# Merged transfers in the attention of a transformer layer with a mixture of experts: stacks by band, four fp16 parts, maxima of two bands

## Chip, cores, metric

One core of one Trainium2 chip. The metric is the device time of one execution in microseconds. The kernel before ran three times: 640.68, 644.3 and 655.09 us, median 644.3.

## What is computed

The input is 16 sequences of 256 tokens with 128 features. One layer follows, with 16 heads of 8 features and 8 experts (512 hidden) beside a shared one:

```python
q, k, v = x @ Wq.T + bq, x @ Wk.T + bk, x @ Wv.T + bv        # 16 heads of 8
attn = softmax(q @ k.T / sqrt(8)) * head_mask
x = layernorm(x + (attn @ v) @ Wo.T + bo)
shared = gelu(x @ Wfc_s + bfc_s) @ Wproj_s + bproj_s
gate = top 2 of softmax(x @ Wr), their sum made 1
x = layernorm(x + shared + sum_e gate_e * (gelu(x @ Wfc[e] + bfc[e]) @ Wproj[e] + bproj[e]))
```

Everything is float32, and the scores are formed by fp16 parts: q and k are split in a high and a low fp16 part each.

## The kernel before

The attention is one program for the five engines, the experts follow behind it. The attention goes by batches (sequences) in 20 steps. In step t several batches are in work, each at another stage: batch t+1 ("ahead") is projected to q and k, batch t ("new") is laid into the stacks, batch t-1 ("now") has its scores formed and their row maxima taken, batch t-2 ("late") has its shifted scores formed, exponentiated and multiplied with v, batch t-3 ("last") is transposed and normalised, batch t-4 ("gone") projected and given its residual and layer norm. All orders are written out by hand; each engine runs its list in program order and waits on semaphores.

*Stacks.* The 128 partitions are four bands of 32; a band holds four heads. The rows of a band are three terms of 8 rows (q_high, q_high, q_low against k_high, k_low, k_high), so that one matmul over 24 rows gives a score with nearly float32 precision, and below them two rows with the fp16 parts of the negative row maximum, in the k stack two rows of the constant 256. The first scores use 24 rows (`scores`, L571), VectorE takes their maxima (`largest`, L454), and the shifted scores use 26 rows (`shifted_scores`, L587), so that they come out with the maximum subtracted.

*How q and k get there.* ScalarE puts q and k of a batch into `qk` (L372). GpSimd splits them (`split_qk`, L306 and L308). SP sends the parts to rows in DRAM (`send_rows`, four DMAs: L242, L243, L245, L246) and fetches them back, band by band, q and k apart (`load_stacks`, four DMAs for a half of the heads: L230, L231).

*How the maxima get there.* For each half of the heads GpSimd scales and splits them (`split_max`, L294 to L298), TensorE transposes them (`turn_max`, L612), ScalarE copies them (`evacuate_max`, L365), and SP moves them with a DMA for each of two parts and two bands (`load_max`, four DMAs, L220):

```python
for part in range(MAX_PARTS):
    for k in range(BANDS // 2):
        row = (half * (BANDS // 2) + k) * BAND + TERM_ROWS + part
        of = (part * (BANDS // 2) + k) * rows
        sp.dma_start(q_stack[row:row + 1, b.par].rearrange("o g (t q) -> o (g t) q", t=TILES),
                     max_t[of:of + rows, half, :]).then_inc(max_in[half], 16)
```

*TensorE's step.* Eight pairs of heads. Each pair has four matmuls of scores (now) interleaved with four of shifted scores (late), and behind them a piece of other work: projections, a quarter of probabilities times v (`quad`, L605), transposes, or blank matmuls of a zero tile (`keep_clock`, L554). Ahead of the first and the fifth pair `wait_for_shifted` waits for the maxima of the half (`max_in`). The first maxima of batch `now` are transposed behind the sixth pair (needed at the first pair of the next step), the second ones behind the second pair of the next step (needed at the fifth). Two buffers in a ring stand between TensorE and ScalarE's exponentials (L359).

*SP's step,* in order: second maxima of `late`, x^T, x, first half of the stacks of `new`, first maxima of `now`, `send_rows` of `ahead`, second half of the stacks, and then, in some steps, loads for the experts: weights (L837, L838) or 780 KB of empty rows written to the slots in DRAM (L841).

*GpSimd's step:* `split_max(late, 1)`, `make_x1(gone)`, `add_bias(last)` (L317, which waits for x), `split_max(now, 0)`, `split_qk(ahead)`.

Of the kernel before, what the change touches and what calls it, by code (L numbers as in the profile page):

```python
# [7 lines left out]
F16 = mybir.dt.float16  # L8
# [4 lines left out]
P = 128  # L13
D = 128
HEADS = 16
# [59 lines left out]
def build_attention(nc, a):  # L75

    ctx = ExitStack()
    with ctx:
        def sb(name, shape, dt=F32):
            return ctx.enter_context(nc.sbuf_tensor(name, shape, dt))  # L80
# [5 lines left out]
            return ctx.enter_context(nc.semaphore(name))  # L86


        q_rows = nc.dram_tensor("q_rows", [2, TERM_ROWS, HEADS, SEQ], F16, kind="Internal").ap()
        k_rows = nc.dram_tensor("k_rows", [2, TERM_ROWS, HEADS, SEQ], F16, kind="Internal").ap()  # L90


        wq = sb("wq", [D, D])
# [21 lines left out]
        z = sb("z", [P, TILES, D])  # L115
        qk = sb("qk", [D, 2, SEQ])
        qk_parts = sb("qk_parts", [D, 2, 2, 2, SEQ], F16)
        q_stack = sb("q_stack", [P, 2, IN_BAND, SEQ], F16)
        k_stack = sb("k_stack", [P, 2, IN_BAND, SEQ], F16)
        v_aug = sb("v_aug", [P, 2, TILES, HEADS, 32])  # L120
        row_max = sb("row_max", [P, HEADS, TILES])
        max_scaled = sb("max_scaled", [P, 2, HALF * TILES])
# [26 lines left out]
        def filled(key):  # L149
            return place[key] + 1  # L150
# [43 lines left out]
        @block.sync  # L194
        def _(sp):
            def load_xt(b):
                if b.n >= 3:
                    sp.wait_ge(v_projected, b.n - 2)
                sp.dma_start(x_t[:, b.n % 3], a["x_t"][:, b.n * SEQ:(b.n + 1) * SEQ]).then_inc(xt_in[b.n % 3], 16)

            load_xt(Batch(0))
            for tile, name in ((wq, "wq_t"), (wk, "wk_t"), (bq, "bq"), (bk, "bk")):
                sp.dma_start(tile[:], a[name]).then_inc(qk_weights_in, 16)
            load_xt(Batch(1))
            for tile, name in ((bv, "bv"), (wo, "wo_t"), (wv, "wv_t")):
                sp.dma_start(tile[:], a[name]).then_inc(weights_in, 16)
            sp.dma_start(mask_col[:], a["mask"].unsqueeze(1).to_broadcast([HEADS, DH])).then_inc(weights_in, 16)
            sp.dma_start(bo_row[:], a["bo"].partition_broadcast(P)).then_inc(bcast_in, 16)

            sp.wait_ge(k_cleared, 1)  # L210

            def load_max(b, half):

                sp.wait_ge(max_evacuated, 2 * b.n + half + 1)
                rows = IN_BAND * TILES
                for part in range(MAX_PARTS):
                    for k in range(BANDS // 2):
                        row = (half * (BANDS // 2) + k) * BAND + TERM_ROWS + part
                        of = (part * (BANDS // 2) + k) * rows
                        sp.dma_start(q_stack[row:row + 1, b.par].rearrange("o g (t q) -> o (g t) q", t=TILES),  # L220
                                     max_t[of:of + rows, half, :]).then_inc(max_in[half], 16)

            def load_stacks(b, half):
                if b.n >= 2:

                    sp.wait_ge(ring_filled, filled(("pair", b.n - 2, (half + 1) * PAIRS // 2 - 1)))
                for band in range(half * (BANDS // 2), (half + 1) * (BANDS // 2)):
                    rows = slice(band * BAND, band * BAND + TERM_ROWS)
                    heads = slice(band * IN_BAND, (band + 1) * IN_BAND)
                    sp.dma_start(q_stack[rows, b.par], q_rows[b.par, :, heads]).then_inc(stacks_in[b.par][half], 16)  # L230
                    sp.dma_start(k_stack[rows, b.par], k_rows[b.par, :, heads]).then_inc(stacks_in[b.par][half], 16)  # L231

            def send_rows(b):

                q_to = q_rows[b.par].rearrange("(r d) h t -> (d h) r t", r=TERMS)
                k_to = k_rows[b.par].rearrange("(r d) h t -> (d h) r t", r=TERMS)
                q_part, k_part = qk_parts[:, b.par, 0], qk_parts[:, b.par, 1]
                if b.n >= 2:
                    for half in range(2):
                        sp.wait_ge(stacks_in[b.par][half], 64 * b.half)  # L240
                sp.wait_ge(qk_split, 2 * b.n + 1)
                sp.dma_start(q_to[:, 0:1], q_part[:, 0:1]).then_inc(rows_out[b.par], 16)  # L242
                sp.dma_start(k_to[:, 2:3], k_part[:, 0:1]).then_inc(rows_out[b.par], 16)  # L243
                sp.wait_ge(qk_split, 2 * b.n + 2)
                sp.dma_start(q_to[:, 1:3], q_part[:, 0:2]).then_inc(rows_out[b.par], 16)  # L245
                sp.dma_start(k_to[:, 0:2], k_part[:, 0:2]).then_inc(rows_out[b.par], 16)  # L246

            send_rows(Batch(0))

            def step(t):  # L250
                further, ahead, new, now, late, last = (Batch(t - back) for back in range(-2, 4))
                if late.exists():
                    load_max(late, 1)
                if further.exists():
                    load_xt(further)
                if last.exists():
                    if last.n >= 2:
                        sp.wait_ge(xb_made, last.n - 1)
                    sp.dma_start(x_in[:, last.par], a["x"][last.n * SEQ:(last.n + 1) * SEQ, :].rearrange("(t p) d -> p t d", p=P))\
                      .then_inc(x_loaded[last.par], 16)  # L260
                if new.exists():
                    sp.wait_ge(rows_out[new.par], 64 * (new.half + 1))
                    load_stacks(new, 0)
                if now.exists():
                    load_max(now, 0)
                if ahead.exists():
                    send_rows(ahead)
                if new.exists():
                    load_stacks(new, 1)
                load_for_moe(sp, a, t // 2, t % 2)  # L270

            run_steps(step)

        @block.gpsimd
        def _(pool):
# [24 lines left out]
            def split_qk(b):  # L300

                parts = qk_parts[:, b.par]
                pool.wait_ge(ring_emptied, emptied(("k", b.n)))
                if b.n >= 2:
                    pool.wait_ge(rows_out[b.par], 64 * b.half)
                nc.gpsimd.tensor_scalar(parts[:, :, 0], qk[:], 1.0, 1.0, ALU.mult, ALU.mult).then_inc(qk_split, 1)  # L306
                pool.wait_ge(qk_split, 2 * b.n + 1)
                nc.gpsimd.tensor_tensor(parts[:, :, 1], qk[:], parts[:, :, 0], ALU.subtract).then_inc(qk_split, 1)  # L308
# [27 lines left out]
            def step(t):  # L336
                ahead, new, now, late, last, gone = (Batch(t - back) for back in range(-1, 5))
                if late.exists():
                    split_max(late, 1)
                if gone.exists():  # L340
                    make_x1(gone)
                if last.exists():
                    add_bias(last)
                if now.exists():
                    split_max(now, 0)
                if ahead.exists():
                    split_qk(ahead)

            run_steps(step)

        @block.scalar
        def _(act):
# [8 lines left out]
            def evacuate_max(b, half):  # L361
                act.wait_ge(max_turned, 2 * b.n + half + 1)
                if b.n >= 1:
                    act.wait_ge(max_in[half], 64 * b.n)
                nc.scalar.activation(max_t[:, half], turned_max, ACT.Copy).then_inc(max_evacuated, 1)  # L365

            def evacuate(which, b, bias):
# [66 lines left out]
        def _(dve):  # L434

            nc.vector.memset(blank[:], 0.0).then_inc(blank_made, 1)
            nc.vector.memset(k_stack[:], MAX_UNIT).then_inc(k_cleared, 1)
            nc.vector.memset(v_aug[:], 0.0).then_inc(bv_made, 1)
            dve.wait_ge(bv_made, 1)
            for s in range(2):  # L440
# [91 lines left out]
        def _(pe):  # L532
# [16 lines left out]
            def keep_clock(times):  # L549

                if begun[0] >= 2:
                    pe.wait_ge(ring_emptied, begun[0] - 1)
                for _ in range(times):
                    nc.tensor.matmul(ring_ps[:, begun[0] % 2, 1].rearrange("p t q -> p (t q)"), blank[:, 0:P], blank[:],  # L554
                                     start=True, stop=True)
# [6 lines left out]
            def wait_for_scores(b, h):  # L562

                if h % HALF == 0:
                    pe.wait_ge(stacks_in[b.par][h // HALF], 64 * (b.half + 1))
                if b.n >= 1 or h >= 2:
                    pe.wait_ge(max_done, HEADS * b.n + h - 1)

# [7 lines left out]
            def wait_for_shifted(b, n):  # L576

                p = n // 2
                if n % HALF == 0:
                    pe.wait_ge(max_in[n // HALF], 64 * (b.n + 1))  # L580
                if n % 2 == 0:
                    begin(("pair", b.n, p))

# [1090 lines left out]
```

## Time and profile before

| | |
|---|---|
| runs | 640.68, 644.3, 655.09 us |
| profiled execution | 645.69 us, of which the span 643.9 |
| mean granted clock of TensorE | 0.808 |
| attention | from 0 to some 332 us |
| TensorE busy | 464.4 us (72%) |
| VectorE, ScalarE, GpSimd busy | 396.3, 297.7, 284.9 us |

Lines such as L571 are lines of the kernel before. A clock of 1.00 is 2.4 GHz, of 0.50 is 1.2 GHz. PE is TensorE, DVE VectorE, ACT ScalarE, POOL GpSimd, SPq SP's issuing of DMAs. A row of the timeline has start, duration, engine, line, operation and what it writes and reads; in brackets stands how long the engine had been idle before it, and what ended that.

### The profile page before, as it was taken

What the parts mean: (1) busy time and instruction counts of PE and PEld (TensorE: products, weight loads), DVE (VectorE), ACT (ScalarE), POOL (GpSimd) and SP (SyncE); (2) the same over time, 40 slices, a digit from 0 to 9 for tenths busy, and PEclk for the clock granted to TensorE, in tenths of its full rate; (3) what the DMA queues carried; (4) which work ended last, traced back from release to release, by engine and by line L of the source; (5) the groups of instructions that cost most, each with busy time, mean ns of one, the idle gap of its engine ahead of it and who ended that gap; (6) DMA issues with size and microseconds to landing.
All of it is one profiled execution on the core that took longest, in us unless ns stands there. A gap on an engine that the chain in (4) does not pass through costs nothing. (4 is left out here: it accounts for less than half of the span.)

```text
span 643.9 us, 14396 instructions
## 1 busy us (share of the span) xinstructions
PE 464.4 (72%) x5143; PEld 307.3 (48%) x5143; DVE 396.3 (62%) x856; ACT 297.7 (46%) x519; POOL 284.9 (44%) x398
## 2 busy tenths in 40 slices
PE   5887887989879887789792099930059999999000
PEld 2333444444434444344352089920049999998000
DVE  3655776666757656545665767720039999998066
ACT  1155665655646655444521477720024554554025
POOL 5211343332333332222215178877305666666366
PEclk9988899778978869755866599975579999999555
DMA  3212234242333433232204011111192111111093
GB/s 82 62 54 69 69 100 117 73 116 69 96 86 98 116 101 90 64 97 80 76 10 120 22 47 44 44 46 54 36 294 55 39 45 44 35 39 43 2 283 109
DMA packets 72393, 50.31 MB, mean 78 GB/s; under 512 B 9450, under 2 KB 64884, under 8 KB 72324
## 3 DMA queue, kind: packets, MB, share of 16 engines
q1 hardware_dynamic: 67780, 40.92, 23.2%
q0 software_dynamic: 4544, 8.47, 4.1%
q8 instruction: 44, 0.72, 0.5%
q14 instruction: 25, 0.20, 0.1%
HBM read 24.96 MB, written 22.95 MB: 74 GB/s over the span
## 5 line engine op out<-in xcount | busy, mean ns | idle before, releaser
L454 DVE TENSOR_REDUCE row_max<-s_ps 128x2 f32<-128x512 f32 x256 | 165.5, 685 | 111.0 <-PE s_ps L571 109.7
L359 ACT ACTIVATE probs<-ring_ps 128x1024 f32<-128x1024 f32 x128 | 130.9, 1023 | 115.8 <-PE ring_ps L587 115.8
L571 PE MATMUL s_ps<-k_stack,q_stack 24*128 24x256 f16 x512 | 95.0, 310 | 39.6 <-DMA q_stack<-max_t 36.7
L1452 ACT ACTIVATE hid_r<-h_ps_r,bias 128x256 f32<-128x256 f32 x156 | 61.2, 475 | 108.1 <-PE h_ps_r L977 108.0
L1380 POOL DMA_INDIRECT results<-gated,dest x78 | 78.9, 1012 | 65.3 <-DVE gated L1481 52.2
L587 PE MATMUL ring_ps<-q_stack,k_stack 26*128 26x256 f16 x512 | 96.0, 314 | 3.6 <-DMA q_stack<-max_t 3.6
L571 PEld LDWEIGHTS s_ps<-k_stack,q_stack 24*128 24x128 f16 x512 | 40.2, 101 | 105.4 <-DMA q_stack<-max_t 46.1
L605 PE MATMUL av_ps<-probs,v_aug 128*32 128x256 f32 x1024 | 88.6, 476 | 0.0
L961 POOL DMA_INDIRECT slots<-rows,slot_at x64 | 70.9, 1107 | 32.4 <-issue 18.9
L989 PE MATMUL y_ps_r<-w,hid_r 128*128 x312 | 58.2, 220 | 0.0
L990 PE MATMUL y_ps_r<-w,hid_r 128*128 x312 | 57.9, 219 | 0.0
L988 PE MATMUL y_ps_r<-w,hid_r 128*128 x312 | 57.6, 220 | 0.0
L1406 PE MATMUL t_ps<-ident_h,w_or_slots 128*128 128x128 f16 x156 | 15.7, 225 | 46.1 <-DMA w_or_slots<-slots 46.1
L1492 DVE SCALAR_TENSOR_TENSOR hid_r<-hid_r 128x1024 f16<-128x1024 f32 x39 | 47.8, 1225 | 1.3
L605 PEld LDWEIGHTS av_ps<-probs,v_aug 128*32 128x32 f32 x1024 | 31.1, 128 | 36.6 <-issue 26.7
L975 PE MATMUL h_ps_r<-rows,w 128*128 128x256 f16 x156 | 43.1, 276 | 3.3 <-DVE rows L1471 3.3
L587 PEld LDWEIGHTS ring_ps<-q_stack,k_stack 26*128 26x128 f16 x512 | 41.1, 103 | 7.2 <-DMA q_stack<-max_t 4.3
L976 PE MATMUL h_ps_r<-rows,w 128*128 128x256 f16 x156 | 43.1, 276 | 0.0
L977 PE MATMUL h_ps_r<-rows,w 128*128 128x256 f16 x156 | 43.1, 276 | 0.0
L294 POOL TENSOR_SCALAR max_scaled<-row_max 128x16 f32<-128x16 f32 x32 | 6.6, 205 | 79.9 <-DVE row_max L454 78.7
L317 POOL TENSOR_TENSOR xb<-x_in,out_bias 128x256 f32<-128x256 f32 x16 | 12.0, 752 | 60.7 <-DMA x_in<-in_x 60.7
L554 PE MATMUL ring_ps<-blank 128*128 128x512 f16 x109 | 37.1, 447 | 0.5 <-ACT probs L359 0.5
(172 smaller groups left out, 1030.9 us busy)
## 6 DMA issues: line engine op xcount, KB each, us to landing
slots<-empty_row SPq DMA_DIRECT2D x6, 780.0 KB, 5.6
expert<-results SPq DMA_DIRECT2D x16, 256.0 KB, 5.0
w_or_slots<-slots SPq DMA_DIRECT2D x3, 1040.0 KB, 12.6
q_stack<-q_rows SPq DMA_DIRECT2D x64, 48.0 KB
k_stack<-k_rows SPq DMA_DIRECT2D x64, 48.0 KB
w_or_slots<-in_w_fc SPq DMA_DIRECT2D x9, 256.0 KB, 2.8
w_or_slots<-in_w_proj SPq DMA_DIRECT2D x9, 256.0 KB, 3.3
x_t<-in_x_t SPq DMA_DIRECT2D x16, 128.0 KB, 2.3
```

The costliest lines, as they stand in the source:

```text
L359: nc.scalar.activation(probs[:, n % PROBS], ring(key), ACT.Exp, scale=SCORE_SCALE).then_inc(ring_emptied, 1)
L454: nc.vector.tensor_reduce(row_max[:, h], s1_ps[:, h % 2], AX_X, ALU.max, negate=True).then_inc(max_done, 1)
L571: mm = nc.tensor.matmul(s1_ps[:, h % 2, t], band_of(q_stack, b, h, TERM_ROWS)[:, t * P:(t + 1) * P], band_of(k_stack, b, h, TERM_ROWS), st ...
L587: mm = nc.tensor.matmul(ring(("pair", b.n, p))[:, n % 2, t], band_of(k_stack, b, h, rows)[:, t * P:(t + 1) * P], band_of(q_stack, b, h, ro ...
L605: mm = nc.tensor.matmul(av_ps[32 * j:32 * j + 32, r], v_aug[:, b.par, t, s * HALF + r * 4 + j], probs[:, (PAIRS * b.n + 2 * n + j // 2) % ...
L961: nc.gpsimd.indirect_dma_start(out=a["slots"][:, :], out_offset=bass.IndirectOffsetOnAxis(ap=slot_at[:, k, t:t + 1], axis=0), in_=rows[:, ...
L988: nc.tensor.matmul(y_ps, h_hi[:, units], one_of(w16[:, 0], e, lo, hi), start=False, stop=False)
L989: nc.tensor.matmul(y_ps, h_hi[:, units], one_of(w16[:, 1], e, lo, hi), start=False, stop=False)
L990: mm = nc.tensor.matmul(y_ps, h_lo[:, units], one_of(w16[:, 0], e, lo, hi), start=False, stop=(c == CHUNKS - 1))
L1380: nc.gpsimd.indirect_dma_start(out=a["results"][:, :], out_offset=bass.IndirectOffsetOnAxis(ap=dest[:, t.buf, half:half + 1], axis=0), in_ ...
L1452: act_ = nc.scalar.activation(hid[:, t.buf % 2, cols], h_ps[:, t.buf % 2, cols], ACT.Gelu_apprx_tanh, scale=1.0 / UNIT, bias=bias[:, t.buf ...
L1492: nc.vector.scalar_tensor_tensor(out=hid16[:, t.buf, 1], in0=hid[:, t.buf % 2], scalar=X_UNIT, in1=hid16[:, t.buf, 0], op0=ALU.mult, op1=A ...
```

## The change

q and k get one tensor in DRAM (`qk_rows`, with six terms) and one tile (`qk_stack`, in which q and k of a batch lie beside each other in a partition). A band's q and k rows come with one DMA instead of two (two for a half instead of four), the parts go out with two instead of four, and the maxima of two bands come with one DMA whose destination is two partitions 32 apart (two for a half instead of four). GpSimd's `add_bias` moves behind both splits. Fourteen blank matmuls stand ahead of the wait for the first maxima of the first batch. The counts on the semaphores follow.

```diff
@@ -86,8 +86,7 @@
             return ctx.enter_context(nc.semaphore(name))
 
 
-        q_rows = nc.dram_tensor("q_rows", [2, TERM_ROWS, HEADS, SEQ], F16, kind="Internal").ap()
-        k_rows = nc.dram_tensor("k_rows", [2, TERM_ROWS, HEADS, SEQ], F16, kind="Internal").ap()
+        qk_rows = nc.dram_tensor("qk_rows", [2, 2 * TERMS, DH, HEADS, SEQ], F16, kind="Internal").ap()
 
 
         wq = sb("wq", [D, D])
@@ -115,8 +114,8 @@
         z = sb("z", [P, TILES, D])
         qk = sb("qk", [D, 2, SEQ])
         qk_parts = sb("qk_parts", [D, 2, 2, 2, SEQ], F16)
-        q_stack = sb("q_stack", [P, 2, IN_BAND, SEQ], F16)
-        k_stack = sb("k_stack", [P, 2, IN_BAND, SEQ], F16)
+        qk_stack = sb("qk_stack", [P, 2, 2, IN_BAND, SEQ], F16)
+        q_stack, k_stack = qk_stack[:, :, 0], qk_stack[:, :, 1]
         v_aug = sb("v_aug", [P, 2, TILES, HEADS, 32])
         row_max = sb("row_max", [P, HEADS, TILES])
         max_scaled = sb("max_scaled", [P, 2, HALF * TILES])
@@ -212,38 +211,32 @@
             def load_max(b, half):
 
                 sp.wait_ge(max_evacuated, 2 * b.n + half + 1)
-                rows = IN_BAND * TILES
+                rows = BANDS // 2 * IN_BAND * TILES
                 for part in range(MAX_PARTS):
-                    for k in range(BANDS // 2):
-                        row = (half * (BANDS // 2) + k) * BAND + TERM_ROWS + part
-                        of = (part * (BANDS // 2) + k) * rows
-                        sp.dma_start(q_stack[row:row + 1, b.par].rearrange("o g (t q) -> o (g t) q", t=TILES),
-                                     max_t[of:of + rows, half, :]).then_inc(max_in[half], 16)
+                    row = half * (BANDS // 2) * BAND + TERM_ROWS + part
+                    sp.dma_start(q_stack[row:row + BAND + 1:BAND, b.par].rearrange("k g (t q) -> k (g t) q", t=TILES),
+                                 max_t[part * rows:(part + 1) * rows, half, :]).then_inc(max_in[half], 16)
 
             def load_stacks(b, half):
                 if b.n >= 2:
 
                     sp.wait_ge(ring_filled, filled(("pair", b.n - 2, (half + 1) * PAIRS // 2 - 1)))
+                terms = qk_rows[b.par].rearrange("(i r) d h t -> (r d) i h t", i=2)
                 for band in range(half * (BANDS // 2), (half + 1) * (BANDS // 2)):
                     rows = slice(band * BAND, band * BAND + TERM_ROWS)
                     heads = slice(band * IN_BAND, (band + 1) * IN_BAND)
-                    sp.dma_start(q_stack[rows, b.par], q_rows[b.par, :, heads]).then_inc(stacks_in[b.par][half], 16)
-                    sp.dma_start(k_stack[rows, b.par], k_rows[b.par, :, heads]).then_inc(stacks_in[b.par][half], 16)
+                    sp.dma_start(qk_stack[rows, b.par], terms[:, :, heads]).then_inc(stacks_in[b.par][half], 16)
 
             def send_rows(b):
 
-                q_to = q_rows[b.par].rearrange("(r d) h t -> (d h) r t", r=TERMS)
-                k_to = k_rows[b.par].rearrange("(r d) h t -> (d h) r t", r=TERMS)
-                q_part, k_part = qk_parts[:, b.par, 0], qk_parts[:, b.par, 1]
+                parts, rows = qk_parts[:, b.par], qk_rows[b.par].rearrange("s d h t -> (d h) s t")
                 if b.n >= 2:
                     for half in range(2):
-                        sp.wait_ge(stacks_in[b.par][half], 64 * b.half)
+                        sp.wait_ge(stacks_in[b.par][half], 32 * b.half)
                 sp.wait_ge(qk_split, 2 * b.n + 1)
-                sp.dma_start(q_to[:, 0:1], q_part[:, 0:1]).then_inc(rows_out[b.par], 16)
-                sp.dma_start(k_to[:, 2:3], k_part[:, 0:1]).then_inc(rows_out[b.par], 16)
+                sp.dma_start(rows[:, 0:2 * TERMS:2 * TERMS - 1], parts[:, :, 0]).then_inc(rows_out[b.par], 16)
                 sp.wait_ge(qk_split, 2 * b.n + 2)
-                sp.dma_start(q_to[:, 1:3], q_part[:, 0:2]).then_inc(rows_out[b.par], 16)
-                sp.dma_start(k_to[:, 0:2], k_part[:, 0:2]).then_inc(rows_out[b.par], 16)
+                sp.dma_start(rows[:, 1:2 * TERMS - 1], parts.rearrange("p s i t -> p (s i) t")).then_inc(rows_out[b.par], 16)
 
             send_rows(Batch(0))
 
@@ -259,7 +252,7 @@
                     sp.dma_start(x_in[:, last.par], a["x"][last.n * SEQ:(last.n + 1) * SEQ, :].rearrange("(t p) d -> p t d", p=P))\
                       .then_inc(x_loaded[last.par], 16)
                 if new.exists():
-                    sp.wait_ge(rows_out[new.par], 64 * (new.half + 1))
+                    sp.wait_ge(rows_out[new.par], 32 * (new.half + 1))
                     load_stacks(new, 0)
                 if now.exists():
                     load_max(now, 0)
@@ -302,7 +295,7 @@
                 parts = qk_parts[:, b.par]
                 pool.wait_ge(ring_emptied, emptied(("k", b.n)))
                 if b.n >= 2:
-                    pool.wait_ge(rows_out[b.par], 64 * b.half)
+                    pool.wait_ge(rows_out[b.par], 32 * b.half)
                 nc.gpsimd.tensor_scalar(parts[:, :, 0], qk[:], 1.0, 1.0, ALU.mult, ALU.mult).then_inc(qk_split, 1)
                 pool.wait_ge(qk_split, 2 * b.n + 1)
                 nc.gpsimd.tensor_tensor(parts[:, :, 1], qk[:], parts[:, :, 0], ALU.subtract).then_inc(qk_split, 1)
@@ -339,12 +332,12 @@
                     split_max(late, 1)
                 if gone.exists():
                     make_x1(gone)
-                if last.exists():
-                    add_bias(last)
                 if now.exists():
                     split_max(now, 0)
                 if ahead.exists():
                     split_qk(ahead)
+                if last.exists():
+                    add_bias(last)
 
             run_steps(step)
 
@@ -361,7 +354,7 @@
             def evacuate_max(b, half):
                 act.wait_ge(max_turned, 2 * b.n + half + 1)
                 if b.n >= 1:
-                    act.wait_ge(max_in[half], 64 * b.n)
+                    act.wait_ge(max_in[half], 32 * b.n)
                 nc.scalar.activation(max_t[:, half], turned_max, ACT.Copy).then_inc(max_evacuated, 1)
 
             def evacuate(which, b, bias):
@@ -434,7 +427,7 @@
         def _(dve):
 
             nc.vector.memset(blank[:], 0.0).then_inc(blank_made, 1)
-            nc.vector.memset(k_stack[:], MAX_UNIT).then_inc(k_cleared, 1)
+            nc.vector.memset(k_stack, MAX_UNIT).then_inc(k_cleared, 1)
             nc.vector.memset(v_aug[:], 0.0).then_inc(bv_made, 1)
             dve.wait_ge(bv_made, 1)
             for s in range(2):
@@ -562,7 +555,7 @@
             def wait_for_scores(b, h):
 
                 if h % HALF == 0:
-                    pe.wait_ge(stacks_in[b.par][h // HALF], 64 * (b.half + 1))
+                    pe.wait_ge(stacks_in[b.par][h // HALF], 32 * (b.half + 1))
                 if b.n >= 1 or h >= 2:
                     pe.wait_ge(max_done, HEADS * b.n + h - 1)
 
@@ -576,8 +569,10 @@
             def wait_for_shifted(b, n):
 
                 p = n // 2
+                if b.n == 0 and n == 0:
+                    keep_clock(14)
                 if n % HALF == 0:
-                    pe.wait_ge(max_in[n // HALF], 64 * (b.n + 1))
+                    pe.wait_ge(max_in[n // HALF], 32 * (b.n + 1))
                 if n % 2 == 0:
                     begin(("pair", b.n, p))
 
```

## Rows read from the trace of the kernel before

**Rows 1.** The page: TensorE's busy tenths in 40 slices of 16.1 us, and its clock.
```profile
PE   5887887989879887789792099930059999999000
...
PEclk9988899778978869755866599975579999999555
```

**Rows 2.** Waits (us in total, times, longest), and one line by operation.
```profile
POOL xb L317 <- DMA x_in<-in_x: 60.7, 15, 12.6
PE s_ps L571 <- DMA q_stack<-max_t: 36.7, 25, 4.0
...
PE ring_ps L587 <- DMA q_stack<-max_t: 3.6, 2, 2.6
...
L612 PE MATMUL misc_ps<-ident,max_parts 128*32 128x128 f16 x32 | 7.8, 244 | 2.2 <-POOL max_parts L298 2.0
```

**Rows 3.** Timeline of the first maxima of a batch, 152 to 170 us.
```profile
152.82 0.22 PE L612 MATMUL misc_ps<-ident,max_parts 128*32 128x128 f16 x1
...
153.11 0.27 ACT L365 ACTIVATE max_t<-misc_ps 32x128 f16<-32x128 f16 x1
...
153.40 2.70 SPq L220 DMA_DIRECT2D q_stack<-max_t  x4
...
157.23 0.28 PE L571 MATMUL s_ps<-k_stack,q_stack 24*128 24x256 f16 x1 [1.03 <-DMA q_stack<-max_t]
...
169.02 0.27 ACT L365 ACTIVATE max_t<-misc_ps 32x128 f16<-32x128 f16 x1 [0.43 <-PE misc_ps L612]
```

**Rows 4.** Timeline of SP and TensorE, 176 to 184 us; DMA issues by line.
```profile
176.79 0.38 SPq L841 DMA_DIRECT2D slots<-empty_row  x1
177.22 3.58 SPq L220 DMA_DIRECT2D q_stack<-max_t  x4
...
183.28 0.39 PE L571 MATMUL s_ps<-k_stack,q_stack 24*128 24x256 f16 x1 [3.17 <-DMA q_stack<-max_t]
...
slots<-empty_row SPq DMA_DIRECT2D x6, 780.0 KB, 5.6
```

**Rows 5.** Issues by tile (ns shortest, median, longest), landings, a large issue.
```profile
L220 SPq DMA_DIRECT2D q_stack<-max_t x128: 634/635/1393, 27.9 to 317.7; - x128
...
L230 SPq DMA_DIRECT2D q_stack<-q_rows x64: 295/368/632, 12.0 to 291.5; - x64
...
L246 SPq DMA_DIRECT2D k_rows<-qk_parts x16: 469/469/478, 10.0 to 269.6; - x16
...
DMA to landing us min/median/max: 1.5/1.9/2.9
...
345.24 0.71 SPq L1080 DMA_DIRECT2D rows<-rows  x1
```

**Rows 6.** Windows: us, busy PE, PEld, DVE, ACT, POOL, clock, DMA share, GB/s.
```profile
33.40:312.50 279.10, 239.61 (x2280) 118.29 (x2281) 175.82 (x333) 158.00 (x234) 84.59 (x182) 0.81 0.31 86
...
52.40:55.60 3.20, 3.20 (x20) 1.50 (x22) 1.91 (x4) 1.91 (x3) 0.00 (x0) 0.50 0.35 100
...
318.40:332.00 13.60, 12.54 (x85) 6.33 (x86) 8.02 (x15) 4.48 (x5) 1.14 (x1) 0.50 0.20 59
```

**Rows 7.** Timeline of ScalarE, first maxima of the last two batches.
```profile
286.82 0.27 ACT L365 ACTIVATE max_t<-misc_ps 32x128 f16<-32x128 f16 x1 [0.89 <-PE misc_ps L612]
...
308.39 0.27 ACT L365 ACTIVATE max_t<-misc_ps 32x128 f16<-32x128 f16 x1 [0.88 <-PE misc_ps L612]
```

**Rows 8.** A window with only loads of maxima.
```profile
58.00:58.50 0.50, 0.50 (x10) 0.25 (x9) 0.17 (x2) 0.42 (x3) 0.00 (x0) 1.00 0.03 4
```

**Rows 9.** Timeline of SP and TensorE, 27 to 34 us.
```profile
27.85 2.84 SPq L220 DMA_DIRECT2D q_stack<-max_t  x4
...
28.00 0.60 PE L554 MATMUL ring_ps<-blank 128*128 128x512 f16 x2
...
29.55 0.82 PE L554 MATMUL ring_ps<-blank 128*128 128x512 f16 x3
...
33.42 0.39 PE L571 MATMUL s_ps<-k_stack,q_stack 24*128 24x256 f16 x1 [3.05 <-DMA q_stack<-max_t]
```


## The prediction, made before the changed kernel was run

> **What bounds the kernel now.** I read the page first: its 40 slices show that the first 332 us, the attention, are TensorE's (eight or nine tenths busy) and that the granted clock there is not steady; the experts behind it are touched by no line of the diff, so I leave them at their time [rows 1]. Then the table of waits: in the attention TensorE waits for one thing, the row maxima that a DMA brings into the query stack, 36.7 + 3.6 us in 25 + 2 stalls [rows 2]. In the timeline these stalls are two in a step, ahead of its first and of its fifth pair. Sixteen are small (0.19 to 1.12 us, 13.7 us in all, such as the 1.03 at 157.23), eleven are larger (1.66 to 4.01 us, 26.5 in all) [rows 3, 4].
>
> The timeline gives the chain of a small one [rows 3]: the transpose of the maxima at 152.82, ScalarE's copy at 153.11, SP from 153.40 with four issues in 2.70 us (0.635 each and a gap of 0.05 [rows 5]), so the last at 155.47; the scores go on at 157.23, 1.75 us after that issue. TensorE had run out of other work 1.03 us before.
>
> The second thing is the clock. The windows have 0.81 as its mean from 33.4 to 312.5 and 0.50 from 318.4 to 332: at two levels, 1.00 (2.4 GHz) and 0.50 (1.2 GHz), that is 106 + 13.6 = 120 us at the lower one [rows 6]. What it costs: from the copy of one batch's first maxima to the next one's is 15.91 us at 2.4 GHz (153.11 to 169.02), less its two stalls of 1.03 and 1.12 that is 13.8; at 1.2 GHz, and without a stall, it is 21.57 (286.82 to 308.39) [rows 3, 7]. So a microsecond at 1.2 GHz costs 1 - 13.8/21.57 = 0.36 us, and 120 of them 43 us. Following the windows through the stage I find twelve falls, the first in the 3.05 us stall before 33.4, the last in the 2.58 us one before 319.5; ten fall during or just after one of the eleven larger stalls, only two after one of the sixteen small ones. The two costs are one: long stalls, then a slow clock.
>
> **The change, part by part.** *Maxima, 4 transfers to 2.* Two issues fewer, 2 x 0.685 = 1.37 us earlier. The trace has no such transfer. An issue from SBUF into SBUF costs 0.635 us (2 KB) to 0.71 (2 MB) [rows 5], so I take 0.64; 1.37 each, twice as much, would be the other end and undo the gain. Landing: each transfer now fills two stack rows from sixteen packets of 256 bytes. In a half microsecond with nothing but such loads, sixteen engines were busy 3% for 4 GB/s, that is 2 KB or eight packets in 0.24 us of engine time, 30 ns each [rows 8]. If all ran beside each other nothing is added, if one engine had all, 0.48 us; I take eight in a line, 0.24, the middle. That leaves a shift of 1.13 us (0.9 to 1.37).
> The Trainium skill, DMA: Bandwidth & Descriptors, section "Why a DMA increments its semaphore by 16 and not by 1", speaks against the merge here: a transfer is spread over the largest number of engines, up to 16, that divides the slowest dimension of both sides. The new destination has two rows, so it would run on two engines where one of eight source rows could use eight. No run shown so far has this; by it the eight in a line are what happens, and if it does not hold the sum is 2.4 us better.
>
> Against the small stalls 1.13 us is enough: all sixteen go, 13.7 us. What is late next there is TensorE itself: between transpose and need lie 3.4 us of its own work (152.82 to 156.20), the chain shrinks from 4.41 to 3.28.
> Five of the larger ones (1.88, 3.17, 1.95, 4.01, 2.25) have a cause of their own: SP issues the 780 KB of empty slots straight ahead of the second maxima of a step (176.79 and 177.22); they need 5.6 us to land, and the maxima come in behind them [rows 4]. Here the whole queue counts. From the load of a batch's first maxima to the empty slots SP has four loads, four sends, four stack loads. Half of each go: 1.37 + 0.95 (sends of 0.37 to 0.47) + 0.8 (stacks of 0.36) = 3.1 us earlier [rows 5], against a TensorE that is 1.0 earlier for the small stall it lost: 2.1, less 0.24, 1.86 each, 9.3 in all. The other five (2.44, 1.66, 1.68, 1.81, 2.58) give 1.13 each, 5.65. Stalls together: 28.7 us. The last load of the attention is among these.
>
> *Blanks.* Fourteen stand where the first stall is (3.05 us at 33.42). Three blanks take 0.82 us, two 0.60, so 0.22 each more [rows 9]: 3.1 us and 0.2 to begin, from 30.37 to 33.6: what the maxima would have given (32.3) they take back, 0.2 us late. A blank at 1.2 GHz would be 0.43 and the row 6 us, 2.8 lost once; but TensorE is at 2.4 GHz there.
>
> *GpSimd's order.* The bias addition waits for its input, 60.7 us in 15 waits [rows 2], and held up the splits behind it. TensorE paid little: 2.0 us waiting for split maxima [rows 2], which go. Behind the bias addition now stands only the next step's split, needed half a step later; its sum is wanted by VectorE most of a step later. I price that at nothing; if this cover were gone it would cost the 0.75 us of the addition a step, 11 us.
>
> *Stacks and sends.* The bytes are the same, issue and landing (1.5 to 2.9 us [rows 5]) are off TensorE's path, which waits for no stack in a step: nothing. SP waits for more of these steps (for scores read), with nothing urgent behind.
>
> *Clock.* Four falls stood in stalls that keep over 1 us (2.44, 3.17, 4.01, 2.58 less their shifts: 1.3, 1.3, 2.2, 1.5): those four, the first at 52.4 and the last at 318.4, lasted 3.2 + 6.8 + 6.8 + 13.6 = 30 us [rows 6], and I keep them. The other 90 us at 0.36 are 32.2. As small stalls led to a fall twice, I give one more fall of average length back, 120/12 x 0.36 = 3.6: 28.6 us.
>
> Sum: 28.7 + 28.6 + 2.0 - 0.2 = 59.1 us off the profiled execution's 645.7 (643.9 span and 1.8 around it): 586.6. The median of the runs shown, 644.3, lies 1.4 below that execution: **585 us**.
>
> **Rivals.** *The clock comes up altogether.* With no fall left 15 steps take 15 x 13.8 = 207 where they took 280.8 (from the copy 0.29 us ahead of SP's load at 27.85 to 308.39 [rows 7, 9]), 73.8 off, and the end 4.9 + 2.6: 644.3 - 81 = 563. For it: over the sixth and seventh slice (80 to 113 us) the clock held at nine tenths or more through stalls near 1 us [rows 1]. Against: the empty slots still collide. 0.15.
> *The clock gives nothing back.* Stalls go, falls come as before: 644.3 - 30.9 = 613 us. For it: two falls behind small stalls, and the low stretch over the slices from 274 to 306, in which TensorE was busy 8 and 7 tenths [rows 1], so work alone does not raise it. 0.20.
> *The merged loads don't land earlier* (issue doubled, or packets in a line behind other traffic): the stalls and the falls stay, the GpSimd and SP terms remain, 640. Against: nothing in the trace issues as slowly as a rule (0.71 at most, with single outliers to 1.4). 0.06.
> *Slower, by landing.* The same load with its packets on few engines, queued behind the stack transfers now issued closer to it: it is slower from the point where landing takes more than 1.75 + 1.37 = 3.1 us. At 4.1, 27 loads x 1.0 = 27 us longer: 671. The rule of the skill above is what would cause it. Against: the trace's loads beside other traffic land within 2.4 us of the last issue as a rule, at worst in the 3.4 from 30.05 to 33.42 [rows 9]. 0.03.
> Main forecast 0.56, 572 to 600.
>
> **How the numbers follow.** Runs shown spread from 640.7 to 655.1, so some 2% is what can be told from no change: 631.4 is the border. The main case, the full clock and the stalls alone (0.91 together) are under it: faster 0.91; the fourth 0.06 is the same; slower 0.03. The range takes in the first two and nearly all of the third: 562 to 619.
>
> **What would show it.** Right: waits for maxima from 40 us to about 12, small ones gone, two issues of about 0.64 a load; landing within 2.0 us of the second; mean clock of the attention above 0.90 and steps of 14 us; no fall before 40 us. Wrong, step by step: an issue of 1 us or more (shift); 1 us stalls that stay with early issues (landing); stalls gone but the clock at 0.8 (clock, then 613); stalls of the empty slots unchanged (queue); VectorE or ScalarE waits in TensorE's place, which would show as steps over 14.5 us at 2.4 GHz.

## The result, and the profile after the change

The changed kernel takes **571.45 us** (median of 10 runs, 569.35 to 577.99), the kernel before beside it 644.92 (10 runs, 636.49 to 655.09): a ratio of 0.891, with an interval of 0.886 to 0.895. Medians here and below are of all runs; ratios and their intervals are of the fast runs alone, which leaves out executions more than 1.5% above the fastest of their kernel. The forecast was 585 us with a range of 562 to 619. The profiled execution took 570.43 us, 75.3 less than the one of before.

The page of the kernel after, first its span, TensorE's tenths in 40 slices (of 14.2 us now), its clock and the packets:

```profile
span 568.6 us, 14264 instructions
...
PE   5999999999999997995229995001899999996000
...
PEclk9999999999999996799559999555999999999555
...
DMA packets 70215, 50.29 MB, mean 88 GB/s; under 512 B 7274, under 2 KB 62708, under 8 KB 70148
```

Where before showed sevens and eights through the attention and a clock that went down in most slices [rows 1], TensorE is now at nine tenths for fourteen slices in a row and the clock stays up for fifteen. The windows say it in numbers (us, then the busy time of PE, PEld, DVE, ACT and POOL, the clock, DMA share, GB/s):

```profile
31.00:250.00 219.00, 207.88 (x2341) 106.69 (x2340) 177.23 (x343) 162.19 (x241) 86.94 (x187) 0.96 0.41 111
34.60:217.50 182.90, 173.50 (x2020) 90.08 (x2020) 154.44 (x298) 139.96 (x210) 78.38 (x167) 1.00 0.44 121
216.40:233.60 17.20, 16.69 (x126) 7.40 (x128) 8.70 (x17) 6.80 (x9) 1.74 (x6) 0.50 0.25 69
```

The clock of the attention is 0.96 (0.81 before [rows 6]), and in this execution one of the twelve falls is left: 17.2 us at 1.2 GHz, from 216.4. The waits (us in total, times, longest):

```profile
POOL max_scaled L287 <- DVE row_max L447: 86.3, 32, 9.4
...
PE s_ps L564 <- DMA qk_stack<-max_t: 3.8, 3, 3.2
...
POOL xb L310 <- DMA x_in<-in_x: 3.6, 2, 2.4
```

TensorE's 40.3 us of waiting for maxima [rows 2] are 4.8: 3.8 by this table and 1.0 ahead of the last load, which the table puts down to the ring between TensorE and ScalarE, but the row at 248.74 below to the maxima. GpSimd waits 3.6 us for x instead of 60.7; its largest wait is now for VectorE's row maxima, which are what it works on. The timeline has the chain of the last load of maxima in the attention (the second half of the last batch), as [rows 3] had it for the first half of an earlier batch:

```profile
246.19 0.27 ACT L358 ACTIVATE max_t<-misc_ps 32x128 f16<-32x128 f16 x1
...
246.49 1.04 SPq L217 DMA_DIRECT2D qk_stack<-max_t  x2
...
248.74 0.33 PEld L582 LDWEIGHTS ring_ps<-qk_stack 26*128 26x128 f16 x4 [1.27 <-DMA qk_stack<-max_t]
```

The tile's own list of issues (ns shortest, median, longest) gives 506 ns for one:

```profile
L217 SPq DMA_DIRECT2D qk_stack<-max_t x64: 495/506/1095, 25.5 to 247.0; - x64
```

Two issues in 1.04 us put the start of the last at 246.49 + 1.04 - 0.51 = 247.02, 0.53 behind the first, where it was 2.07 behind it. From there to the use are 1.72 us, before 1.75: the landing did not grow. So the maxima come 1.5 us earlier after their copy. A step without a stall at 2.4 GHz is 13.6 us, from copy to copy:

```profile
81.86 0.27 ACT L358 ACTIVATE max_t<-misc_ps 32x128 f16<-32x128 f16 x1
...
95.48 0.27 ACT L358 ACTIVATE max_t<-misc_ps 32x128 f16<-32x128 f16 x1
```

The one long stall that is left has SP's queue ahead of it:

```profile
208.43 0.36 SPq L832 DMA_DIRECT2D w_or_slots<-in_w_fc  x1
208.83 0.43 SPq L833 DMA_DIRECT2D w_or_slots<-in_w_proj  x1
209.31 0.43 SPq L836 DMA_DIRECT2D slots<-empty_row  x1
...
210.99 1.64 SPq L217 DMA_DIRECT2D qk_stack<-max_t  x2
...
216.91 0.39 PE L564 MATMUL s_ps<-qk_stack 24*128 24x256 f16 x1 [3.19 <-DMA qk_stack<-max_t]
```

Weights for the experts go out ahead of the 780 KB of empty slots here, so these are issued only 1.68 us ahead of the second maxima. In five other steps they now go out 3.4 us ahead of them, and TensorE stops for it in one of the five only, for 0.26 us:

```profile
139.72 0.38 SPq L836 DMA_DIRECT2D slots<-empty_row  x1
...
142.83 0.27 ACT L358 ACTIVATE max_t<-misc_ps 32x128 f16<-32x128 f16 x1
143.12 1.05 SPq L217 DMA_DIRECT2D qk_stack<-max_t  x2
```

Before it was 0.43 us in [rows 4], and 0.4 to 1.3 us in the five steps with a long stall behind the slots. Now all five have the same distance (from 85.27 against 88.66 to 194.19 against 197.59).

**Where the 75.3 us went.** The fifteen steps from the first copy to the last took 280.8 us [rows 7, 9] and take 215.1 (25.22 to 240.28): 65.8 off. The end, with its last stall and its low clock, is 7.2 shorter, the start 2.3. The start is not the change's: its length differs between executions, and in another one of the changed kernel (`after_again` below) the first copy stands at 27.78, later than before (27.56). By cause, as an estimate with the prediction's 0.36: 40.3 - 4.8 = 35.5 us of stalls, of which the new blanks take 3.0 back (below); 103 us fewer at 1.2 GHz at 0.36 each, 37; GpSimd's late splits, 2.0; the start, 2.3. These make 73.8.

### The profile page after: what moved, and what is told of

It is laid out like the page before. It is cut to its first block and busy times, and to the rows that moved or that the text cites. A ratio compares the mean times of both kernels' runs of the same rounds, so it can differ in the third digit from the quotient of the medians.

```text
span 568.6 us, 14264 instructions
## 1 busy us (share of the span) xinstructions
PE 423.9 (75%) x5157; PEld 291.6 (51%) x5157; DVE 394.0 (69%) x856; ACT 296.4 (52%) x519; POOL 285.5 (50%) x398
## 2 busy tenths in 40 slices
DMA packets 70215, 50.29 MB, mean 88 GB/s; under 512 B 7274, under 2 KB 62708, under 8 KB 70148
## 5 line engine op out<-in xcount | busy, mean ns | idle before, releaser
L564 PE MATMUL s_ps<-qk_stack 24*128 24x256 f16 x512 | 85.1, 277 | 10.0 <-DMA qk_stack<-max_t 3.8
L582 PE MATMUL ring_ps<-qk_stack 26*128 26x256 f16 x512 | 84.6, 277 | 1.0 <-ACT probs L352 1.0
L600 PE MATMUL av_ps<-probs,v_aug 128*32 128x256 f32 x1024 | 72.0, 401 | 0.0
L564 PEld LDWEIGHTS s_ps<-qk_stack 24*128 24x128 f16 x512 | 34.8, 94 | 69.7 <-issue 36.4
L600 PEld LDWEIGHTS av_ps<-probs,v_aug 128*32 128x32 f32 x1024 | 27.4, 112 | 26.3 <-issue 10.6
L1462 DVE COPY bias<-b_units 128x4 f32 x39 | 7.1, 183 | 47.5 <-issue 47.5
L1484 DVE TENSOR_SCALAR hid_r<-hid_r 128x1024 f16<-128x1024 f32 x39 | 27.1, 694 | 14.7 <-ACT hid_r L1447 14.7
L582 PEld LDWEIGHTS ring_ps<-qk_stack 26*128 26x128 f16 x512 | 34.9, 94 | 3.3 <-issue 1.5
```

What stands on the lines that cost most here:

```text
L564: mm = nc.tensor.matmul(s1_ps[:, h % 2, t], band_of(q_stack, b, h, TERM_ROWS)[:, t * P:(t + 1) * P], band_of(k_stack, b, h, TERM_ROWS), st ...
L582: mm = nc.tensor.matmul(ring(("pair", b.n, p))[:, n % 2, t], band_of(k_stack, b, h, rows)[:, t * P:(t + 1) * P], band_of(q_stack, b, h, ro ...
L600: mm = nc.tensor.matmul(av_ps[32 * j:32 * j + 32, r], v_aug[:, b.par, t, s * HALF + r * 4 + j], probs[:, (PAIRS * b.n + 2 * n + j // 2) % ...
```

## The experiments

**The four parts of the change, taken out one at a time.** Theory: the time is that of the maxima, which the shorter loads bring earlier; the clock follows the stalls. Rivals: the merged stacks and sends do it through SP's queue; GpSimd's order does; the blanks hold the clock.

Maxima again as four transfers, the rest as after:

```diff
-                rows = BANDS // 2 * IN_BAND * TILES
+                rows = IN_BAND * TILES
                 for part in range(MAX_PARTS):
...
+                    for k in range(BANDS // 2):
+                        row = (half * (BANDS // 2) + k) * BAND + TERM_ROWS + part
...
```

> The changed kernel (571.5 us) with the maxima back to four transfers a load, the rest of the change kept. Theory (two issues fewer take the small stalls away, and without stalls the clock stays up): the stalls of about 1 us come back, falls of the clock with them; 610 to 635 us. Rival (the shorter queue of SP as a whole, stacks and sends, gave the gain): 575 to 590 us.

Measured: 617.38 us (613.24 to 620.77, 4 runs; before beside it 648.84), 0.952 of before (0.943 to 0.961). Its waits and one stall in the timeline:

```profile
PE s_ps L566 <- DMA qk_stack<-max_t: 26.0, 24, 1.9
...
PE ring_ps L584 <- DMA qk_stack<-max_t: 2.3, 2, 1.3
```

```profile
90.34 2.69 SPq L219 DMA_DIRECT2D qk_stack<-max_t  x4
...
94.16 0.28 PE L566 MATMUL s_ps<-qk_stack 24*128 24x256 f16 x1 [1.02 <-DMA qk_stack<-max_t]
```

Nearly every load makes TensorE wait about 1 us again, and none above 1.9: the small stalls are the four issues, and the long ones of before (up to 4.0) are not. The clock falls seven times here, behind stalls no longer than that.

Stacks and sends of q and k apart, the rest as after:

```diff
-                    sp.dma_start(qk_stack[rows, b.par], terms[:, :, heads]).then_inc(stacks_in[b.par][half], 16)
+                    sp.dma_start(q_stack[rows, b.par], q_rows[b.par, :, heads]).then_inc(stacks_in[b.par][half], 16)
+                    sp.dma_start(k_stack[rows, b.par], k_rows[b.par, :, heads]).then_inc(stacks_in[b.par][half], 16)
...
```

> The changed kernel with the stacks and sends of q and k apart again (eight and four DMAs a step), maxima merged. Theory: small stalls stay away; the empty slots are issued 1.7 us later and collide with the second maxima in some steps again, with a fall behind each: 575 to 595 us. Rival (the queue is what counts): 610 us or more.

Measured: 594.26 us (590.30 to 613.76, 5 runs), 0.914 (0.907 to 0.921). The profiled execution is the longest of the five (613.76 us), so it shows which waits come and not how many the median run has. Its waits, a collision in its timeline, and the windows on both sides of that stall's end:

```profile
PE s_ps L569 <- DMA q_stack<-max_t: 13.5, 6, 3.6
```

```profile
88.47 0.38 SPq L841 DMA_DIRECT2D slots<-empty_row  x1
...
90.22 1.28 SPq L218 DMA_DIRECT2D q_stack<-max_t  x2
...
95.49 0.39 PE L569 MATMUL s_ps<-k_stack,q_stack 24*128 24x256 f16 x1 [2.05 <-DMA q_stack<-max_t]
```

```profile
88.00:95.60 7.60, 5.30 (x56) 2.90 (x57) 5.56 (x14) 5.15 (x10) 4.31 (x9) 0.99 0.80 190
95.60:105.00 9.40, 9.40 (x71) 4.06 (x69) 4.02 (x7) 3.72 (x5) 1.27 (x2) 0.50 0.06 17
```

The small stalls are gone, but for one of 1.0 us; the six that are left all stand behind the empty slots, issued 0.4 to 2.6 us ahead of the maxima (1.75 in the one shown) where the whole change has 3.4 in most steps, and the clock falls right behind each. So the merged stacks and sends count through SP's queue: some 22 us (594.26 against the 572.40 of the next kernel, on the same chip), which the prediction had inside one term.

GpSimd's bias addition ahead of the splits again; the blanks left out:

```diff
                 if gone.exists():
                     make_x1(gone)
+                if last.exists():
+                    add_bias(last)
```

> The changed kernel with the bias addition ahead of GpSimd's splits again. Theory: with the small stalls gone the split of the first maxima has less room, the wait for x (about 3 us before) shows at the transpose of the maxima with up to 1 us a step: 572 to 587 us. Rival (order costs nothing, as the 2.0 us of waiting in the trace before say): 570 to 574 us.

```diff
-                if b.n == 0 and n == 0:
-                    keep_clock(14)
```

> The changed kernel without the fourteen blank matmuls. Theory: TensorE stands about 2 us before the first shifted scores, the clock falls near 30 us and is back some 3 to 10 us later: 572 to 576 us. Rival A (blanks cost more than they give): 569 to 571 us. Rival B (a fall at the start persists): 580 us or more.

Measured: 572.40 us (568.08 to 577.37, 4 runs; 0.877 to 0.893 of before) and 575.55 (573.21 to 578.59, 4 runs; 0.882 to 0.896). Neither is told apart from the changed kernel. With the bias addition first TensorE waits 0.4 us for the splits in all, not the up to 1 us a step of the theory. The profile says more of the blanks than the time does. The copies of the first maxima of the first two batches, without them:

```profile
26.19 0.27 ACT L358 ACTIVATE max_t<-misc_ps 32x128 f16<-32x128 f16 x1 [3.59 <-PE misc_ps L605]
...
39.41 0.27 ACT L358 ACTIVATE max_t<-misc_ps 32x128 f16<-32x128 f16 x1
```

and with them:

```profile
25.22 0.27 ACT L358 ACTIVATE max_t<-misc_ps 32x128 f16<-32x128 f16 x1 [3.06 <-PE misc_ps L607]
...
41.46 0.27 ACT L358 ACTIVATE max_t<-misc_ps 32x128 f16<-32x128 f16 x1
```

The first step is 13.2 us without the blanks and 16.2 with them. The stall that they were to bridge (3.05 us [rows 9]) is gone by the merged transfers alone, and the clock holds without them (1.00 from 30 to 200 us in that execution), so the fall near 30 us that the theory expected does not come, though the time lies in its range. In this step the blanks cost 3.0 us. That the run without them is no faster has its place later in the profile: its first copy is 1.0 us later, TensorE's waits for maxima are 7.2 us instead of 3.8 (the collision near 217 us is 4.13 long instead of 3.19, another at 118.61 is 1.55), and the time at 1.2 GHz is 20 us instead of 17. Whether leaving the blanks out causes these later stalls is not shown.

**Single parts on the kernel before,** the same edits the other way round: merged maxima alone, then merged stacks and sends alone.

> The kernel before with the merged maxima alone. Theory (the maxima carry the gain, stalls first and clock behind them): 580 to 605 us, stalls of 1 us gone, those behind the empty slots still there. Rival (only the four parts together do it): 620 us or more.

> The kernel before with merged stacks and sends alone. Theory: small stalls stay, since the chain from the transpose of the maxima to their landing is as long as before; only the collisions with the empty slots ease: 625 to 643 us. Rival (SP's queue is what bounds): below 610 us.

Measured: 597.35 us (583.30 to 604.67, 4 runs, too scattered for an interval) and 632.69 (621.60 to 638.45, 4 runs; 0.959 to 0.994 of before), with 645.59 (637.78 to 657.13) for before. Waits of the first, and then of the second, from executions of 600.30 and 638.45 us:

```profile
PE s_ps L569 <- DMA q_stack<-max_t: 18.8, 7, 5.2
```

```profile
PE s_ps L566 <- DMA qk_stack<-max_t: 31.5, 23, 4.5
...
PE misc_ps L607 <- POOL max_parts L293: 3.9, 6, 1.9
```

With the two kernels above these make a square (two merges, each there or not): neither merge 645, stacks and sends 633 (617 with order and blanks), maxima 597 (594), both 571. By these medians the maxima are worth 46 to 48 us, the stacks and sends 12 alone and 23 to 26 where the maxima are merged too. These sizes are rough: the corners ran on different chips and two of them scatter by 17 and 21 us. Between the fastest executions of this round (637.78, 621.60, 583.30) the maxima are worth 54 us and the stacks and sends 16, so that the two together are worth more than their sum is not shown; that the maxima are worth the most is (0.952 of before without their merge, 0.914 without the other). The second kernel shows also where GpSimd's order matters: with bias first and four maxima transfers TensorE waits 3.9 us for the splits; with everything merged and the bias first it waits 0.4 in all.

**The clock by itself.** The kernel before with five blank matmuls ahead of every wait for maxima, so that the maxima come no earlier but TensorE works meanwhile:

```diff
                 if n % HALF == 0:
+                    keep_clock(5)
                     pe.wait_ge(max_in[n // HALF], 64 * (b.n + 1))
```

> The kernel before with five blank matmuls (1.1 us at 2.4 GHz) ahead of each wait for maxima: stalls are filled and not shortened. It parts the two terms. Theory (clock and stalls are two terms of 30 to 43 us each, and blanks in the stalls hold the clock): mean clock of the attention above 0.9, 605 to 625 us. Rival (blanks don't hold it, the long stalls behind empty slots let it fall all the same): clock at 0.8, 640 to 655 us.

Measured: 613.31 us (611.64 to 623.06, 5 runs), 0.956 (0.945 to 0.967). Windows of its attention and the page's clock:

```profile
31.00:305.00 274.00, 250.29 (x2523) 122.27 (x2521) 181.85 (x349) 163.97 (x242) 88.82 (x190) 0.96 0.34 93
```

```profile
PEclk9999999996999997989975799955599999999555
```

The profile is of an execution of 621.97 us. No transfer was changed (from the last issue of maxima to their landing it takes 1.72 us in the median, as before), and some 28 us, 4.4%, went by the clock: 0.81 to 0.96 in the attention, some 25 us at 1.2 GHz instead of 120. In the kernel before, the stalls caused most of the falls, and the falls cost some 28 us beside the 40 of the stalls.

**The landing.** Both kernels with a semaphore of its own for each transfer of maxima, two transfers in one and four in the other:

```diff
-        max_in = [sem("max_in0"), sem("max_in1")]
+        max_in = [[sem(f"max_in{half}{i}") for i in range(2)] for half in range(2)]
```

> The changed kernel with a semaphore of its own for each of the two transfers of maxima, so that the trace tells their landing. Theory (the packets of a two-row destination go on two engines, eight in line): landing about 0.25 us later than with four transfers, some 1.8 to 2.1 us against 1.6 to 1.8. Rival (they spread as before): no difference. Time as the changed kernel's, 566 to 575 us.

> The changed kernel with four transfers of maxima a load as in the kernel before and a semaphore for each, for their landing: 1.6 to 1.8 us from issue, 610 to 625 us in all, as with four transfers on one semaphore.

One run each: 569.05 us, as forecast, and 629.75, above the 610 to 625 that were forecast. The packed trace holds the time of every increment that a transfer makes on its semaphore, and with it the landing. A transfer of the kernel before makes nine increments: one about 1 us behind the start of its issue, and eight at 1.6 to 1.7 us where nothing is in the way. A merged one makes three: one at 0.9 us, and two at 1.7 us. From the start of a load's last issue to the last increment are 1.72 us with four transfers (median of 32 loads in the kernel before; 1.71 for a single transfer here) and 1.68 with two (the changed kernel; 1.67 for a single transfer here). With one increment for each engine (the rule of the Trainium skill that the next section cites) these are eight engines and two, as the theory has it; but the merged transfers land no later, as the rival has it. From the first issue of a load to its landing it is 3.78 us before and 2.23 after: the 1.5 us again.

The increments show a second gain. In the kernel before, five of the sixteen loads of first maxima land late, 2.4 to 3.3 us behind the last issue instead of 1.72; in four of the five a single one of the 36 increments is late. In the changed kernel all sixteen land in 1.66 to 1.69. The merge of the maxima decides it: with it and the stacks apart they land in 1.66 to 1.72, and with the stacks merged and the maxima apart five of sixteen are late again (2.1 to 2.6). A transfer that waits for two increments has fewer to be held up by than one that waits for eight; that this is the reason, and what holds the late one, is not shown.

That the engines are fewer shows in the packets too. Pages of the kernels with the maxima apart, the rows apart, and with all transfers as before (the one with the clock held):

```profile
DMA packets 71112, 50.30 MB, mean 82 GB/s; under 512 B 8170, under 2 KB 63604, under 8 KB 71044
```

```profile
DMA packets 71496, 50.30 MB, mean 82 GB/s; under 512 B 8554, under 2 KB 63988, under 8 KB 71428
```

```profile
DMA packets 72394, 50.33 MB, mean 81 GB/s; under 512 B 9450, under 2 KB 64884, under 8 KB 72324
```

Merging the maxima takes 9450 - 8554 = 8170 - 7274 = 896 small packets away, though the maxima themselves are as many packets of 256 bytes as before. 128 transfers of one packet for each of eight engines, less 64 of two, are 896.

**The last collision.** The loads for the experts moved straight behind the second maxima of a step, the rest as after:

```diff
+                load_for_moe(sp, a, t // 2, t % 2)
...
-                load_for_moe(sp, a, t // 2, t % 2)
```

> The changed kernel with the loads for the experts and the empty slots issued straight behind the second maxima of a step instead of at its end, 7 us ahead of the next maxima instead of 2 to 4. Theory (the one stall left, 3.2 us at 217, is the maxima behind 780 KB of empty slots and 512 KB of weights, and the 17 us of 1.2 GHz follow from it): that stall and that low stretch go, 560 to 568 us. Rival (stacks and x land late behind the empty slots instead): 572 us or more, waits for the stacks.

Measured: 568.81 us (564.58 to 573.48, 4 runs), 0.890 (0.879 to 0.902), between the forecast and its rival. The long stall is gone from its trace (the longest is 1.4 us). Against the changed kernel on the same chip:

> The loads for the experts behind the second maxima, once more beside the changed kernel. Theory: without the low stretch behind the last collision (17 us at 0.36, and a stall of 3.2) it is 3 to 9 us faster than the changed kernel beside it. Rival: the low stretch comes in only some executions, less than 2 us between the two medians.

> The changed kernel once more, to stand beside the next one on the same chip: 568 to 574 us.

Measured: 567.63 us (563.29 to 569.35, 6 runs) against 568.74 (567.64 to 573.70, 6 runs). 1.1 us is not told apart in these runs, so the 3 to 9 us of the theory did not come. The two profiled executions show how that can be: in this one of the changed kernel the same collision (3.08 us) is followed by only 3.4 us at 1.2 GHz, not by 17, as the rival has it; and the moved kernel has 13.7 us at 1.2 GHz instead, from 242.8, behind a stall of 1.02. Moved early, the page's clock falls later instead of not at all; the moved kernel first, then the changed one:

```profile
PEclk9999999999999999958559999555999999999555
```

```profile
PEclk9999999999999998998559998555999999999555
```

## Why the prediction was right, and where its terms were off

*Two costs that are one.* It held: the stalls went, and with them eleven of twelve falls. The kernel with the clock held shows that stalls make most of the falls. But the terms that follow missed in their sizes, nearly all to the same side: the result lies just under the main case's own 572 to 600.

*Shift of the maxima.* Mis-sized: 1.13 us taken, 1.5 measured. The issue of the merged load was taken as 0.64 us and is 0.51, though it carries twice as much; and the eight packets in a line, 0.24 us, do not show (1.68 us from the last issue to the landing, 1.72 before). The Trainium skill, DMA: Bandwidth & Descriptors, section "Why a DMA increments its semaphore by 16 and not by 1", says that each engine that a transfer uses writes one increment, and that their number is the largest, up to 16, that divides the slowest dimension of both sides, dimensions of one left out. The increments (three instead of nine, one of them ahead of the data's) and the 896 packets agree with two engines for the merged load and eight for the old one. The rule held, and the 2.4 us that it was to cost did not come.

*Empty slots.* Right in kind, too small: of 3.1 us of queue 2.1 were counted against TensorE, and 1.86 of each of five stalls. The lead of the slots over the maxima grew by 2.5 us (from 0.9 in the mean to 3.4) in five steps, and 0.26 us of stall are left there; a sixth, with weights ahead of the slots, has 3.19. *The other five* were to keep 4.4 us between them and kept 1.0, ahead of the last load. For the other four the prediction had only the shift of the issues; they stood behind the late landings above (0.7 to 1.4 us late), and these went with the merge on top of the shift. *Stacks and sends* were priced at nothing but for their share of the queue, 1.75 us; taken out, they cost some 22 us, stalls and clock together.

Stalls together, the first (3.05) aside: 28.7 us forecast, 40.3 - 3.05 - 4.8 = 32.4 measured.

*Clock.* The largest miss in us: 30 us at 1.2 GHz kept and one more fall, where 17.2 were kept and no other came. 28.6 forecast, 37 by the same 0.36. How much is kept differs between executions: another one of the changed kernel kept 3.4 us. The assumption that failed is that stalls of 1.3 to 2.2 us stay: with a shift of 1.5 and the shorter queue they did not, so nothing was there for the clock to fall on.

*Blanks.* The price was right (14 x 0.22), the reason wrong: they were to fill a stall that would stay, and fill none, since without them TensorE waits only 0.42 us there: the merged load's last issue is 1.5 us earlier, and it landed like the others, where the four of before had taken 3.4 us behind the last issue (30.05 to 33.42 [rows 9]).

*GpSimd's order.* The 2.0 us are gone, but hardly by the order: with the bias addition first and all transfers merged 0.4 us of them come back, and the time is not told apart (572.40 against 571.45).

*The rivals.* The full clock was at 563: the result lies between it and the main case, nearer to it (8 us) than to 585 (13.5). Nothing given back (613) is what the kernel with the maxima apart shows (617), for another reason: its small stalls stayed. Slower by landing did not occur: of its two steps few engines are shown, the later landing is not. For the rival of a clock that gives nothing back the prediction read TensorE's busy tenths from 274 to 306 as 8 and 7; the page has 8 and 9 [rows 1]; and its 30.9 us make 30.5 by the terms of the sum (28.7 + 2.0 - 0.2).

## What to carry to other kernels

A chain of small DMA issues on one queue, between an engine's result and its own next input, is worth counting issue by issue: half the issues gave 1.5 us a load here, and a tensor engine that no longer stops keeps its clock, which by the estimate above doubled the gain. Count the queue too: transfers that are on no path moved a 780 KB write away from the loads that were, and merging them was worth some 12 to 16 us alone and some 22 together with the other merge. A filler put in for a stall should be tried without, once the stall's cause is gone.

## What the hardware showed that was not expected

- The merged issue, one transfer to two partitions, took 0.506 us; each of the two it replaced took 0.635. Its two data increments landed 1.68 us behind the issue, the eight of an old one 1.72; and of sixteen loads of first maxima none was late, where five had been.
- At 1.2 GHz TensorE was busy for 16.69 of 17.20 us in the kernel after, and the clock did not rise in that stretch; the fall came with a stall of 3.19 us, as in the kernel with the rows apart (2.05 us, then 9.40 of 9.40 busy at 0.50). In another execution of the same kernel the same stall (3.08 us) was followed by 3.4 us at 1.2 GHz only.
- Five blank matmuls ahead of each wait are enough to hold 2.4 GHz over most of the attention (0.96), though the maxima come as late as before.
